# Residual sums in PSUM, centred rows turned ahead of their deviation, and new job orders, in a fused decoder layer

### Which function is being tuned?

```python
def ref(x, ctx, ...):                     # x 32x64x256, everything float32
    # 1: three steps of associative attention, 8 heads of 128, over a memory of 256
    K, V = ln(memory) @ Wk.T, ln(memory) @ Wv.T
    xi = ln(x) @ Wq.T
    for _ in range(3):
        xi = entmax15(xi @ K.T * beta) @ V
    x = ln0(x + xi @ Wo.T)
    # 2: cross-attention, 16 heads over 64 context rows with rotated ctx
    q_r = x @ (latent query weights)      # the kernel multiplies the weight chain out first
    x = ln0(x + softmax(q_r @ ctx_r.T) @ ctx_r @ (latent output weights))
    # 3: dense layer
    return ln0(x + x @ (weight * scale).T + bias)
# ln0(y) = (y - mean) / sqrt(var + 1e-5) over 256 columns, no gain and no offset
```

### Which lines change?

- `project`, `project_lat` and `dense` begin with a matmul of the identity with the row to be added, so that PSUM holds the residual sum; VectorE's add is gone for the first two.
- The residual stages 0 and 1 compute mean and variance straight from PSUM, then write `off_mean`, the centred row; the transposes read it. The deviation is applied later: in the scale of Exp for the scores, by ScalarE's new stage `scale_row` for the row that the second residual adds, and in one operation with the bias for the last residual. GpSimd's `bias` stage is gone.
- Waits of TensorE are dropped where another implies them, or hung on the first matmul that needs them.
- The job orders of PE, DVE, ACT and POOL are new, and so is the table of dummy matmuls (93 listed for `("u", "project", 0, 1)` are never issued, because only part 0 of that stage calls `keep_warm`).

```diff
-    "PE": "pppppppppp0000ppp111pp1ppp00000000000011111111111p1pp000000000000p111111111111pp00000p00t0tptt111111"
-           "t1uu1uuttutuuuttutuututftuu",
+    "PE": "ppppppppp0p000ppp1111pppppp00p00000000001111p1111p1111pp000000000000p111111111111000p00000tttt1111t1"
+           "tt1t11uuuututuututuututufuu",
...
-    ("0", "turn", 2, 0): 10, ("p", "prep", 0, 0): 15, ("p", "prep", 19, 0): 23, ("u", "turn_probs", 0, 0): 8,
-    ("t", "turn_probs", 0, 1): 7, ("0", "turn", 1, 1): 3, ("0", "turn", 0, 0): 2, ("p", "prep", 22, 0): 6,
-    ("u", "turn_dense", 0, 0): 1, ("f", "turn_worst", 0, 0): 1, ("t", "project", 0, 2): 1, ("0", "scores", 1, 1): 1,
-    ("t", "turn_probs", 0, 0): 2,
+    ("u", "project", 0, 1): 93, ("p", "prep", 0, 0): 17, ("p", "prep", 22, 0): 8, ("p", "prep", 17, 0): 5,
+    ("0", "turn", 2, 1): 7, ("p", "prep", 18, 0): 3, ("p", "prep", 24, 0): 9, ("0", "turn", 1, 1): 2,
+    ("p", "prep", 3, 0): 1, ("0", "turn", 2, 0): 6, ("0", "turn", 0, 0): 2, ("1", "xi", 1, 0): 4,
+    ("0", "turn", 1, 0): 11, ("1", "scores", 0, 3): 1, ("1", "scores", 2, 2): 1, ("0", "turn", 1, 2): 2,
+    ("u", "turn_probs", 0, 1): 2, ("t", "project_lat", 0, 0): 1, ("t", "turn_probs", 0, 0): 1,
+    ("t", "project", 0, 1): 2, ("0", "scores", 2, 2): 1, ("0", "scores", 1, 1): 1,
...
+                    elif stage == "scale_row":
+                        nc.scalar.activation(row[:, j, :], off_mean[:, j, :], ACT.Copy, scale=row_rstd[:, j:j + 1])._wait_ge(
+                            w.row_step[j], ROW["norm", 0, 0]).then_inc(w.lat_moved[j], 1)
...
-                        nc.scalar.activation(probs[j][:, heads, :], probs[j][:, heads, :], ACT.Exp)._wait_ge(
+                        nc.scalar.activation(probs[j][:, heads, :], probs[j][:, heads, :], ACT.Exp,
+                                             scale=row_rstd[:, j:j + 1])._wait_ge(
...
+                        made = banks[:, LATENT_BANKS[j][s == 2], 0:HID]
+                        dve.wait_ge(w.lat_made[j], MADE[("project", "project_lat", "dense")[s], 0, 3 * (s == 0)])
+                        if s == 2:
+                            nc.vector.scalar_tensor_tensor(y[:, j, :], made, row_rstd[:, at], bias_rows, ALU.mult,
+                                                           ALU.add)._wait_ge(
+                                                               w.row_step[j], ROW["norm", 1, 0]).then_inc(w.row_step[j], 1)
...
+                            nc.vector.bn_stats(row_stats[:, j, :], made).then_inc(w.row_step[j], 1)
+                            nc.vector.bn_aggr(row_mv[:, j, :], row_stats[:, j, :])._wait_ge(
+                                w.row_step[j], done - 4).then_inc(w.row_step[j], 1)
+                            nc.vector.tensor_scalar(off_mean[:, j, :], made, row_mv[:, j, 0:1], None, ALU.subtract)._wait_ge(
+                                w.row_step[j], done - 3).then_inc(w.row_step[j], 1)
...
-                        nc.vector.tensor_tensor(y[:, j, :], made, more, ALU.add).then_inc(w.row_step[j], 1)
...
-                    elif stage == "bias":
-                        nc.gpsimd.tensor_tensor(row_bias[:, j, :], row[:, j, :], bias_rows, ALU.add)._wait_ge(
-                            w.row_step[j], ROW["norm", 1, 0]).then_inc(w.row_pool[j], 1)
...
-                        pe.wait_ge(*xi_there(j, STEPS - 1, q))
+                            matmul(banks[:, one, 0:HID], ident, x[:, j, :], start=True, stop=False)
...
-                        pe.wait_ge(w.row_step[j], ROW["norm", 0, 0])
                         for t in range(CT):
-                            ins_ = transpose(chunks(j)[:, t, :], row[:, j, P * t:P * (t + 1)], ident)
+                            ins_ = transpose(chunks(j)[:, t, :], off_mean[:, j, P * t:P * (t + 1)], ident)
+                            if t == 0:
+                                ins_._wait_ge(w.row_step[j], centred[0])
...
+                        matmul(banks[:, one, 0:HID], ident, row[:, j, :], start=True, stop=False)._wait_ge(
+                            *lat_there(j, "scale_row"))
...
-                        pe.wait_ge(*lat_there(j, "dense_in"))
+                        matmul(banks[:, two, 0:HID], ident, off_mean[:, j, :], start=True, stop=False)._wait_ge(
+                            w.row_step[j], centred[1])
```

More of the change, by code:

```diff
@@ L161, in tile_stages @@
         dve += [one("residual", 1), one("norm", 1), one("residual", 2), one("norm", 2)]
-        act = [one("x_out"), one("queries_out", 0, 0), one("exp", 0, 0), one("exp", 0, 1), one("probs_out", 0, 0),
+        act = [one("x_out"), one("scale_row"), one("queries_out", 0, 0), one("exp", 0, 0), one("exp", 0, 1), one("probs_out", 0, 0),
                one("contexts_out", 0, 0), one("dense_in")]
-        pool = [one("rstd", 0), one("normalise", 0, 0), one("rstd", 1), one("bias"), one("rstd", 2)]
+        pool = [one("rstd", 0), one("normalise", 0, 0), one("rstd", 1), one("rstd", 2)]
         return {"PE": pe, "DVE": dve, "ACT": act, "POOL": pool, "SP": [one("store")]}
@@ L208 @@
     "SP": "ppppptu",
-    "PE": "pppppppppp0000ppp111pp1ppp00000000000011111111111p1pp000000000000p111111111111pp00000p00t0tptt111111"
-           "t1uu1uuttutuuuttutuututftuu",
[L211 to L216, removed]
+    "PE": "ppppppppp0p000ppp1111pppppp00p00000000001111p1111p1111pp000000000000p111111111111000p00000tttt1111t1"
+           "tt1t11uuuututuututuututufuu",
+    "DVE": "pppppppp00000p0010010010000101000010101000010100001010101010p010001111111111111111101110111100000000"
+           "0000000000001001010101000011011010101010101010111111111111111101011010101110000000000000000000000000"
+           "10101010010000111101111111111111111111111111111111tftttttttutuutuuuuutuuttuftuuu",
+    "ACT": "pppppppp0000pp000111pp1000p10100100010110p01p1111000011p1000p100011110101100001011p00p10000111000111"
+           "00110p11110000111000111001111pt1tt11t1t1tuuutuuutuu",
+    "POOL": "pppp0p10101fttuputtuu",
 }
 WARM = {
[4 rows of a table removed]
[6 rows of a table added]
 }
@@ L263, in __init__ @@
         self.row_pool = per_tile("row_pool")
+        self.out_ready = per_tile("out_ready")
         self.out_stored = per_tile("out_stored")
@@ L341, in decoder_kernel @@
         minus_half = sb("minus_half", [P, 2])
-        y, row, row_bias, out_row = (sb(n, [P, TILES, HID]) for n in ("y", "row", "row_bias", "out_row"))
+        y, row, out_row, off_mean = (sb(n, [P, TILES, HID]) for n in ("y", "row", "out_row", "off_mean"))
         row_t = sb("row_t", [P, TILES, CT, P])
@@ L409, in programs @@
             MOVED = tally(tile["ACT"], {})
-            ROW = tally(tile["DVE"], {"residual": 5, "norm": 3, "shift": 2, "sum": 2})
+            ROW = tally(tile["DVE"], {"residual": 5, "norm": 2, "shift": 2, "sum": 2})
+            centred = [ROW["residual", n, 0] - 2 for n in range(2)]
             POOLED = tally(tile["POOL"], {})
@@ L570, in sp_program @@
                         j = "tu".index(c)
-                        sp.wait_ge(w.row_step[j], ROW["norm", 2, 0])
+                        sp.wait_ge(w.out_ready[j], 1)
                         sp.dma_start(out[P * j:P * (j + 1), :], out_row[:, j, :]).then_inc(w.out_stored[j], 16)
@@ L758, in later @@
                     if stage == "residual":
[L759 to L764, removed]
-                        else:
-                            dve.wait_ge(w.lat_made[j], MADE["dense", 0, 0])
-                            dve.wait_ge(w.row_pool[j], POOLED["bias", 0, 0])
-                            made, more = banks[:, LATENT_BANKS[j][1], 0:HID], row_bias[:, j, :]
@@ new lines, in later @@
+                        dve.wait_ge(w.lat_made[j], MADE[("project", "project_lat", "dense")[s], 0, 3 * (s == 0)])
[3 more added lines that the diff above has]
+                                                               w.row_step[j], ROW["norm", 1, 0]).then_inc(w.row_step[j], 1)
+                            nc.vector.bn_stats(row_stats[:, j, :], y[:, j, :])._wait_ge(
+                                w.row_step[j], done - 4).then_inc(w.row_step[j], 1)
+                            nc.vector.bn_aggr(row_mv[:, j, :], row_stats[:, j, :])._wait_ge(
+                                w.row_step[j], done - 3).then_inc(w.row_step[j], 1)
+                        else:
+                            nc.vector.bn_stats(row_stats[:, j, :], made).then_inc(w.row_step[j], 1)
+                            nc.vector.bn_aggr(row_mv[:, j, :], row_stats[:, j, :])._wait_ge(
+                                w.row_step[j], done - 4).then_inc(w.row_step[j], 1)
+                            nc.vector.tensor_scalar(off_mean[:, j, :], made, row_mv[:, j, 0:1], None, ALU.subtract)._wait_ge(
+                                w.row_step[j], done - 3).then_inc(w.row_step[j], 1)
@@ L778, in later @@
                     elif stage == "norm":
+                        dve.wait_ge(w.row_step[j], ROW["residual", s, 0])
```

(71 more changed lines are left out.)

### What did one profiled run look like?

How to read it: one execution, slowest core, us unless ns; L and a number is a source line. 1 busy time by engine, 2 the same in 40 slices (tenths; PEclk the granted TensorE clock), 3 DMA queues, 4 the chain that set the end, 5 groups by cost and what they waited for, 6 DMA issues and landing times.

```text
span 182.7 us, 3395 instructions; the slowest of 8 cores (181.3 to 182.7 us)
## 1 busy us (share of the span) xinstructions
PE 146.5 (80%) x1119; PEld 125.6 (69%) x1119; DVE 134.2 (73%) x443; ACT 93.5 (51%) x220; POOL 17.3 (9%) x53
## 2 busy tenths in 40 slices
PE   6469999709699769977996999799999788979420
PEld 6358886407489557965984899699799678768310
DVE  1523368999998889999898899999812389644770
ACT  2230317298777775679829939797541232310100
POOL 2205200000000120000000000000100110201420
PEclk9979999975879999999999999999999999999965
DMA  5899999400920000000000000600000000000001
GB/s 72 249 309 309 304 279 255 167 2 0 314 91 0 0 0 5 0 0 4 0 0 2 5 0 0 230 4 0 0 2 4 0 4 0 4 0 2 0 17 59
DMA packets 3239, 12.29 MB, mean 67 GB/s; under 512 B 368, under 2 KB 1136, under 8 KB 2288
## 3 DMA queue, kind: packets, MB, share of 16 engines
q1 hardware_dynamic: 3216, 12.00, 22.3%
HBM read 11.74 MB, written 0.26 MB: 66 GB/s over the span
## 4 chain that ended last, share of the span: by engine, by line
PE 42%; DVE 34%; ACT 12%; issue 4%; DMA 3%; POOL 1%; SPq 0%; ACTq 0%; DVEq 0%
DVE moments L693 13%; PE banks L1005 7%; DVE top L661 5%; ACT resid L591 4%; PE banks L1135 4%; PE banks L1042 4%; PE banks L1088 4%; PE banks L1023 4%; PE banks L983 4%; ACT weights_t L600 4%; ACT resid L584 3%; PE banks L992 3%; DMA x<-x_dram 3%; DVE resid L685 3%; PE banks L1128 2%
## 5 line engine op out<-in xcount | busy, mean ns | idle before, releaser
L693 DVE BATCH_NORM_STATS2 moments<-resid 128x6 f32<-128x512 f32 x72 | 47.0, 695 | 3.3 <-ACT resid L584 2.1
L591 ACT ACTIVATE resid<-resid,neg_u 128x256 f32<-128x256 f32 x84 | 35.7, 498 | 17.1 <-DVE neg_u L724 11.5
L1005 PE MATMUL banks<-weights_t,v 128*128 128x128 f32 x192 | 24.7, 280 | 3.5 <-ACT xi_t L604 1.7
L1005 PEld LDWEIGHTS banks<-weights_t,v 128*128 128x128 f32 x192 | 22.8, 191 | 5.3 <-ACT weights_t L600 2.7
L584 ACT ACTIVATE resid<-banks,neg_low 128x256 f32<-128x256 f32 x48 | 18.7, 485 | 7.6 <-DVE neg_low L679 7.6
L969 PE MATMUL banks<-idle 128*128 128x128 f32 x156 | 21.0, 290 | 1.4 <-POOL idle L882 1.4
L969 PEld LDWEIGHTS banks<-idle 128*128 128x128 f32 x156 | 20.0, 204 | 2.0 <-issue 1.5
L992 PE MATMUL banks<-consts,resid 128*128 128x128 f32 x96 | 15.4, 301 | 6.2 <-DVE resid L685 3.4
L661 DVE MAX8 top<-banks 128x8 f32<-128x256 f32 x48 | 18.0, 420 | 2.0 <-PE banks L983 1.6
L992 PEld LDWEIGHTS banks<-consts,resid 128*128 128x128 f32 x96 | 11.2, 151 | 10.1 <-DVE resid L685 7.0
L685 DVE TENSOR_SCALAR resid<-resid,neg_u 128x256 f32<-128x256 f32 x60 | 17.3, 348 | 0.4
(11 more groups left out here) (125 smaller groups left out, 206.0 us busy)
## 6 DMA issues: line engine op xcount, KB each, us to landing
xwo<-xwo_dram SPq DMA_DIRECT2D x2, 1024.0 KB, 11.3
xwq<-xwq_dram SPq DMA_DIRECT2D x2, 1024.0 KB, 15.2
kcq<-kcq_dram SPq DMA_DIRECT2D x2, 768.0 KB, 15.0
wo<-wo_dram SPq DMA_DIRECT2D x1, 1024.0 KB, 12.6
wq<-wq_dram SPq DMA_DIRECT2D x1, 768.0 KB, 8.2
wqr<-wqr_dram SPq DMA_DIRECT2D x1, 768.0 KB, 18.5
wv<-wv_dram SPq DMA_DIRECT2D x1, 512.0 KB, 9.2
kckv<-kckv_dram SPq DMA_DIRECT2D x1, 512.0 KB, 16.1
```

The costliest lines, as they stand in the source:

```text
L591: ins_ = nc.scalar.activation(by_head(resid, j)[:, h, :], by_head(resid0, j)[:, h, :], ACT.Relu, bias=neg_u[:, j, h:h + 1])._wait_ge(w.sol ...
L693: ins_ = nc.vector.bn_stats(moments[:, j, 2 * k:2 * k + 2, :].rearrange("p h m -> p (h m)"), r.rearrange("p h n -> p n h"))._wait_ge(there ...
L1005: ins_ = matmul(quarters(bank)[:, h % 2, :], v[:, t, P * h:P * (h + 1)], weights_t[:, j, h, P * t:P * (t + 1)], start=(t == 0), stop=(t == ...
```

### How fast was the old version?

| | |
|---|---|
| time, median of 3 | 185.94 us (185.26 to 187.0) |
| profiled execution, its own time | 184.21 us |
| its span, slowest core | 182.7 us (cores 181.3 to 182.7) |
| busy: PE, DVE, ACT, POOL | 146.5, 134.2, 93.5, 17.3 us |
| chain that ended last | PE 42%, DVE 34%, ACT 12%, issue 4%, DMA 3% |

### What did the forecast say?

It took the last third as mostly TensorE's chain, broken by softmax waits, and the attention as VectorE-bound. Terms: -3 order, -2.3 and -0.5 centring, -0.7 waits, +0.9 identity matmuls, sum -5.6, about 180.3 us; range 176.8 to 183.8.

### What happened to the run time?

Change in run time: -2.7%.

The changed kernel takes 180.79 us (median of 4 runs, 179.87 to 181.95) where the kernel before took 185.72 us beside it: ratio 0.973, 95% interval 0.970 to 0.976. The profiled execution took 181.95 us, its slowest core spans 180.3 us, the others 176.7 to 179.7. In some executions the cores of one die show a lower granted clock and take longer; times of kernels are compared without these executions, and where a chip gave hardly any other, only its undisturbed cores are compared.

A forecast was written before the change was run, and what follows sets the result against it.

The forecast's parts named there:

- the new job order: Behind the attention: t's queries, scores and latent projection fill TensorE's waits around u's softmax, replacing 3.5 us of filler; net 3 us.
- centring: Between residual add and transposes: turning the centred row first saves 2.3 us on u's tail and 0.5 ahead of the queries.
- the waits: TensorE's waits hung on the matmul itself: less than 1 us saved, entered in the sum as 0.7 us.
- identity matmuls: Added on TensorE in the projections: 0.45 us each, two of four projections paying on the path, 0.9 us cost.
- u's chain runs bare to the end: Tile 1's last products wait behind t's queries and scores: 186.5 us, not faster; within 1% 0.10, slower by over 1% 0.05.
- The attention: Before the last third: bound by VectorE with its amount of work kept, so given no change.

### Why the prediction came out right, term by term

The prediction said 180.3 us (176.8 to 183.8), faster by 5.6 us; measured were 180.79 us and 4.9 us faster (ratio 0.973, interval 0.970 to 0.976). The direction held, and so did the step that brings most of it, the new job order. Of the other two terms of the sum one was far too large (centring) and one too small (the waits).

The account goes by the tail: the stretch from the start of tile 1's last solve result to the end of its last normalised row. It took 49.7 us before and 45.4 in the changed kernel, 4.2 us less.

**The main cause** of the measured gain is the new job order behind the attention, with its own places for the dummies. With new sums and thinned waits in both, the tail takes 48.6 us in the old order and 45.4 in the new, 3.1 us less before rounding; with new sums and the old waits in both, 49.6 and 47.6, 2.0 us less. It was said that t's queries and scores, moved ahead of u's projection, would put t's latent projection into the hole that u's softmax leaves on TensorE. The traces show both sides (thinned waits in both): u's projection ends 4.1 us later after tile 1's last solve (12.5 to 16.6), and then 3.1 us come back up to u's scores (11.6 to 8.5), 3.2 up to its latent projection (17.1 to 13.9) and 0.9 behind it. Net 3 us was forecast; 2.0 to 3.1 were measured, the more with the thinned waits. Taking the filler out of the hole would not have done it: in the kernel before, the last sixteen dummy passes end at 157.63 us, and GpSimd's half of u's probabilities, for which the transposes behind them wait, is itself there only at 157.42.

**Centring first: mis-sized.** It was forecast that turning the centred row at once saves 2.3 us on u's second norm, 0.5 on the first, and that identity matmuls cost 0.9, together 1.9 us. With the new sums alone, in the old order and with the old waits, the tail took 49.6 us against 49.7 before: nothing gained. From the first operation on the sum to the transposes the changed kernel takes 1.32 us where it took 3.48, which is nearly the 2.3; the stretch behind u's latent projection shrank by 1.7 us with the new sums alone (9.0 to 7.3). But the identity matmuls, 0.43 us each, all lay on a saturated TensorE: 0.9 us up to u's projection and 0.9 up to its latent projection. Two of these four had been counted. The first norm was hidden under queries and gave 0.1.

**What centring is worth shows in the new order.** With the old sums in the new order (waits of before) the tail took 57.5 us and the kernel 190.56 us, ratio 1.038; with the new sums, the same order and the same waits the tail took 47.6. In this order nothing covers u's norm, so its length counts: TensorE idles 3.42 us for it instead of 0.76 and comes back at a lower granted clock (0.78 in one stretch of 10 us; queries 5.56 us instead of 3.58). The kernel with the old sums also needed two exchanges in VectorE's queue, so these 10 us are an upper figure for centring. The prediction had named an outcome in which u's chain runs bare to the end, at 186.5 us; this kernel comes near it in kind, and its loss is far larger.

**Waits: mis-sized the other way.** 0.7 us had been given to waits hung on the matmul. Thinning them was worth 1.0 us of tail in the old order (49.6 to 48.6) and 2.2 in the new one (47.6 to 45.4), where u's chain runs from one hop to the next with less other work to cover it. One hop shows it: from the row copy's end to the first query matmul it is 0.68 us with six separate waits ahead, and 0.25 with two and a third on the weight load. TensorE's queue passes such waits 0.105 us apart even when they are long satisfied, and the tail of the new sums has 91 of them with the old waits and 45 with the thinned ones. The Trainium skill, "TensorE: Matmul & The Clock Gate", section "Architectural detail: the array is 16× 32×32, not 1× 128×128", says that TensorE's queue can pull weight loads ahead of matmuls in flight. In a stream of matmuls the trace agrees (a load starts at 156.74 us, its matmul at 156.85, and the matmul before them runs to 157.02); at that hop the load starts only 0.03 us ahead of the matmul with either kind of wait, so loading ahead did not hide the waits there.

**The attention.** No change was forecast, and for the slowest core that is near. On one chip the last solve came at 126.5 to 127.8 us with the old order and the new sums, and at 125.4 to 127.3 in the new order with the waits put back: most cores are earlier by 1 to 2 us, the slowest by 0.5. The profiled execution of the changed kernel is later (126.9 to 131.5 us), and its trace shows two stretches of lower clock. First, all its cores run at a granted clock of 0.81 for 10 to 15 us between 18 and 36 us. With the waits put back the same slices, the fifth to the eighth, stand at nine tenths or more (slowest core):

```profile
PEclk9999999965699999999999999999999999999985
```

Second, the clock is at half near 40 to 52 us, on the two latest cores for about 10 us. The slowest core of the profiled execution, after (PE, PEld, DVE, ACT, POOL busy, granted clock, DMA share, GB/s):

```profile
44.00:48.00 4.00, 4.00 (x33) 3.78 (x34) 4.00 (x16) 2.02 (x6) 0.00 (x0) 0.50 0.01 4
48.00:52.00 4.00, 4.00 (x22) 2.38 (x18) 4.00 (x20) 3.00 (x7) 0.00 (x0) 0.50 0.56 150
```

An early core of the changed kernel on another chip:

```profile
44.00:48.00 4.00, 3.49 (x28) 2.25 (x28) 4.00 (x19) 3.54 (x9) 0.00 (x0) 1.00 0.72 197
48.00:52.00 4.00, 3.45 (x30) 2.81 (x27) 3.76 (x14) 2.76 (x8) 0.00 (x0) 1.00 0.00 0
```

With the waits put back, the two cores with the long spell end the last solve at 127.2 and 127.3 us, the other six at 125.4 to 126.2. As the metric is the slowest core, the earlier ones bring little. That the clock causes the late solve was not tested by itself. The dummies' table is part of it: with the old table in the new order the last solve came at 134.6 to 138.0 us and the kernel took 188.69 us, ratio 1.028. The prediction had set the dummies' new places to zero.

So the total came near partly by luck. The 1.9 us given to centring came to 0.1 by itself. In the tail this left 4.2 us where 5.6 had been summed, and of the waits and the order, which had been given 3.7 us together, came 4.1, split as one counts: 1.0 for the waits and 3.1 for the order if the waits are thinned first, 2.2 and 2.0 if the order is changed first. The last 0.7 us of the measured 4.9 lie outside the tail, where the prediction had put nothing; no run explains them. On a second chip the slowest undisturbed core gained 4.75 us, 0.5 of them outside the tail.

### What carries over to other kernels?

Price an added matmul by whether TensorE has a hole in that stage: here four cheap identity matmuls, 0.43 us each, ate the whole 1.7 us that the centred row had saved behind u's latent projection. Shortening a latency that other work covers brings nothing by itself, but it is what lets a job order drop the cover and use it elsewhere, so try the two together before you judge either. Dummy matmuls and waits are part of the order: when jobs move, place the dummies anew (the old table cost some 10 us here). Drop a wait that another implies even if it is always satisfied (0.105 us each here), and hang the rest on the instruction that needs it.

### What did the runs show of the hardware that was not expected?

- A separate wait costs TensorE's queue 0.105 us even when it is long satisfied: at one hop 0.25 us became 0.68 us with four more of them, and 46 more cost the tail 2.2 us.
- The tail's length repeats within 0.03 us over 20 cores of three runs (45.42 to 45.45 us; only cores at full clock there), while the attention part, with the same instructions, spreads by 4.6 us in one execution (126.9 to 131.5 us).
- VectorE's subtraction of the mean takes 0.49 us with its row in PSUM; the same shape with its row in SBUF took 0.42 in the kernel before.
- In one execution the granted clock of all eight cores stood at 0.81 for 10 to 15 us of the first 36 and then returned to full speed; no core of the kernel before shows that in its trace. That execution was the slowest of its kernel's four (181.95 us, the others 179.87 to 180.86).
